# Regrouping the filler work of a fused attention and FFN kernel: full-precision matrix work in four slots, both heads' queries in one, shared banks for transposed blocks

### What is the reference?

```python
# x: 1024 x 512; 32 heads; q latent 192, kv latent 64, nope 128, rope 64
c_q = x @ w_q_down
q_nope, q_rope = heads(c_q @ w_q_up_nope), rope(heads(c_q @ w_q_up_rope))
c_kv, k_rope = x @ w_kv_down, rope(x @ w_k_rope)
q_lat = einsum('bhsd,hdr->bhsr', q_nope, wuk)
scores = (q_lat . c_kv + q_rope . k_rope) / sqrt(192)
probs = softmax(where(causal, scores, min))
out = (probs @ c_kv) . wuv, heads joined, @ w_out
x = layernorm(x + out)
x = layernorm(x + ffn(x))   # base product, and 8 low-rank experts, the top 2 mixed by a router
```

### What does the change do?

The full-precision work goes from slots 0 to 5 and 9 to 11 into slots 1 (`fuse_q`, then the whole first half of `attend`), 4 (`fuse_out`, then all six transposes of blocks 0 and 1), 9 and 11. The queries of both heads for one half of the columns are made in one slot, 3 (was 4 and 5) and 12 (was 12 and 13). The last product of a query takes 64 rows for each head instead of 128, head 0 on rows 0 to 63 from `st2`, head 1 on rows 64 to 127 from a new tile `st3` that ScalarE fills with two copies per pair; the product of the two low parts on those rows is dropped. Both heads' transposes of a block share one bank. The ScalarE and VectorE work that belongs to them moves along. The order of GpSimd's work is as it was; it has new counts to wait for only.

```diff
 def slot_jobs(g, u):
...
-    names += ["m"] * (u == 2 and nxt) + ["n"] * (u == 3 and old)
+    names = ["n"] * (u == 4 and old) + names + ["m"] * (u == 1 and nxt)
     if nxt:
-        names += {4: ["a_0"], 5: ["b_0"], 12: ["a_1"], 13: ["b_1"]}.get(u, [])
+        names += {3: ["a_0", "b_0"], 12: ["a_1", "b_1"]}.get(u, [])
...
+    if u == 4 and g < PAIRS:
+        names += ["T_0", "T_1"]
...
-            def query(n, c, h, g):
+            def queries(n, c, g):
...
-                if c == 0 and h == 0:
-                    pe.wait_ge(st_rot_hi, 2 * n + 2)
+                if c == 0:
+                    pe.wait_ge(st_rot_hi, 3 * n + 3)
                     pe.wait_ge(st_rot_lo, 2 * n + 2)
-                    pe.wait_ge(st_lat_hi, 2 * n + 2)
+                    pe.wait_ge(st_lat_hi, 3 * n + 3)
                     pe.wait_ge(st_lat_lo, n + 1)
                     pe.wait_ge(dve_freed, free_at(g, "m"))
...
-                pe.matmul(o, st2[:, n % 2, w], c2_ll[:, s], start=False, stop=True).then_inc(job_done, 1)
+                s, o = half(c), []
+                for h in range(2):
+                    w = slice(h * P, (h + 1) * P)
+                    o.append(open_job(g, query_job(n, c, h)))
+                    pe.matmul(o[h], st1_hi[:, n % 2, w], c1_hi[:, s], start=True, stop=False)
+                    pe.matmul(o[h], st1_hi[:, n % 2, w], c1_lo[:, s], start=False, stop=False)
+                    pe.matmul(o[h], st1_lo[:, n % 2, w], c1_hi[:, s], start=False, stop=False)
+                    pe.matmul(o[h], st2[:, n % 2, w], c2_hh[:, s], start=False, stop=False)
+                pe.matmul(o[0], st2[0:R, n % 2, 0:P], c2_ll[0:R, s], start=False, stop=True).then_inc(job_done, 1)
+                pe.matmul(o[1], st3[R:P, n % 2, :], c2_ll[R:P, s], start=False, stop=True).then_inc(job_done, 1)
...
+            def turn_block(g, i):
+
+                pe.wait_ge(exped, UNITS * g + 2 * i + 2)
+                o = open_job(g, f"T_{i}")
+                for x in range(2 * (i + 1)):
+                    h, j = x // (i + 1), x % (i + 1)
+                    mm = pe.transpose(o[:, x * P:(x + 1) * P], probs(2 * i + h)[:, j * P:(j + 1) * P], id32[:, :])
+                mm.then_inc(job_done, 1)
...
             def filler(g, u):
...
-                if u == 0 and old:
+                if u == 1 and nxt:
+                    fuse_q(g + 1, g)
+                if u == 1 and old:
                     start_attend0(g - 1)
-                    attend(g - 1, 0, 0, 2)
-                if u == 1 and old:
-                    attend(g - 1, 0, 2, 4)
-                if u == 2 and nxt:
-                    fuse_q(g + 1, g)
-                if u == 3 and old:
+                    attend(g - 1, 0, 0, 4)
+                if u == 3 and nxt:
+                    queries(g + 1, 0, g)
+                if u == 4 and old:
                     fuse_out(g - 1, g)
-                if u in (4, 5) and nxt:
-                    query(g + 1, 0, u - 4, g)
+                if u == 4:
+                    turn_block(g, 0)
+                    turn_block(g, 1)
...
                 if u == 9 and old:
                     start_attend1(g - 1, g)
-                    attend(g - 1, 1, 0, 2)
-                if u == 10 and old:
-                    attend(g - 1, 1, 2, 4)
+                    attend(g - 1, 1, 0, 4)
                 if u == 11 and old:
                     attend(g - 1, 1, 4, 8)
-                if u in (12, 13) and nxt:
-                    query(g + 1, 1, u - 12, g)
+                if u == 12 and nxt:
+                    queries(g + 1, 1, g)
...
             def rotary_weights(n):          # ScalarE
                 act.wait_ge(ld_qw, UNF * (n + 1))
                 for st, w in ((st1_hi, wr1), (st2, wr2)):
                     act.activation(rot_cols(st, n), w, ACT.Copy).then_inc(st_rot_hi, 1)
+                act.activation(st3[R:P, n % 2, 0:R], wr2[R:P, R:P], ACT.Copy).then_inc(st_rot_hi, 1)
...
+            def put_down_block(g, i):
+
+                if i == 0 and g >= 1:
+                    act.wait_ge(att_done, 2 * g - 1)
+                o = job(g, f"T_{i}")
+                w = (i + 1) * P
+                act.activation(turned(2 * i, 0), laid(o[:, 0:w], i + 1), ACT.Copy)
+                act.activation(turned(2 * i + 1, 0), laid(o[:, w:2 * w], i + 1), ACT.Copy).then_inc(act_freed, 1)
...
             def extra(g, u):                # ScalarE
...
+                if u == 3 and nxt:
+                    copy_query(g + 1, 0, 0, g)
+                    copy_query(g + 1, 0, 1, g)
                 if u in (4, 5) and nxt:
-                    copy_query(g + 1, 0, u - 4, g)
-                if u in (5, 6) and nxt:
-                    turn_query(g + 1, 0, u - 5)
+                    turn_query(g + 1, 0, u - 4)
...
-                if u in (12, 13) and nxt:
-                    copy_query(g + 1, 1, u - 12, g)
+                if u == 12 and nxt:
+                    copy_query(g + 1, 1, 0, g)
+                    copy_query(g + 1, 1, 1, g)
                 if u in (13, 14) and nxt:
                     turn_query(g + 1, 1, u - 13)
```

More of the change, by code:

```diff
@@ L86, in slot_jobs @@
     pair, unit = turned_in(g, u)
-    names = [f"t{unit}_{c}" for c in range(pieces(unit))] if pair >= 0 and not far(pair, unit) else []
+    own = pair >= 0 and unit >= NEAR and not far(pair, unit)
+    names = [f"t{unit}_{c}" for c in range(pieces(unit))] if own else []
     nxt, old = g + 1 < PAIRS, g >= 1
     if g == 0:
-        names += {0: ["A_1"], 1: ["B_1"], 3: ["v_0", "v_1"]}.get(u, [])
-    names += ["m"] * (u == 2 and nxt) + ["n"] * (u == 3 and old)
+        names = {0: ["A_1", "B_1"], 4: ["v_0", "v_1"]}.get(u, []) + names
+    names = ["n"] * (u == 4 and old) + names + ["m"] * (u == 1 and nxt)
     if nxt:
-        names += {4: ["a_0"], 5: ["b_0"], 12: ["a_1"], 13: ["b_1"]}.get(u, [])
+        names += {3: ["a_0", "b_0"], 12: ["a_1", "b_1"]}.get(u, [])
     if old:
         names += {6: ["o_0"], 7: ["o_1"], 8: ["o_2"], 14: ["o_3"], 15: ["o_4", "o_5", "o_6", "o_7"]}.get(u, [])
+    if u == 4 and g < PAIRS:
+        names += ["T_0", "T_1"]
     return names
@@ L104, in evictor @@
 def evictor(name):
+    if name[0] == "T":
+        return "act"
     if name[0] == "t":
@@ L153, in turned_at @@
 def turned_at(pair, unit):
+    if unit < NEAR:
+        return done_at(pair, f"T_{block_of(unit)}")
     return done_at(pair if unit < UNITS - LAG else pair + 1, f"t{unit}_{pieces(unit) - 1}")
@@ L196, in build @@
         st2 = sb("st2", [P, 2, ST_W], F32R)
+        st3 = sb("st3", [P, 2, P], F32R)
         y = sb("y", [P, T, D])
@@ L200, in build @@
         id32 = sb("id32", [P, P])
-        id16 = sb("id16", [P, P], BF16)
-        causal16 = sb("causal16", [P, P], BF16)
         low_col = sb("low_col", [P, UNITS])
@@ L205, in build @@
         inv_col = sb("inv_col", [P, 2, 32])
-        inv_row = sb("inv_row", [32, 2, P])
+        inv_row = sb("inv_row", [32, P])
         rank_sb = sb("rank_sb", [P, T, NE])
@@ L239, in build @@
         key_raw_sb = y[:, 0:2, :].rearrange("p i d -> p (i d)")
+        id16, causal16 = (y[:, 4, R * x:R * x + R].bitcast(BF16) for x in range(2))
         key_swp = y[:, 2:4, :].rearrange("p i d -> p (i d)")
@@ L454, in write_inverse @@
                 sp.wait_ge(inv_ready, 2 * n + c + 1)
-                sp.dma_start(inv_dram[c, :, :].rearrange("h (i p) -> (h i) p", p=P), inv_row[0:8, c, :]
+                sp.dma_start(inv_dram[c, :, :].rearrange("h (i p) -> (h i) p", p=P), inv_row[0:8, :]
                              ).then_inc(inv_written, 16)
@@ L473, in _ @@
             sp.dma_start(xT_sb[:, :, half(1)], xT[:, :, half(1)]).then_inc(ld_x1, 16)
-            sp.dma_start(id16[:, :], ident16).then_inc(ld_id, 16)
-            sp.dma_start(causal16[:, :], mask16).then_inc(ld_id, 16)
+            sp.dma_start(id16, ident16).then_inc(ld_id, 16)
+            sp.dma_start(causal16, mask16).then_inc(ld_id, 16)
             sp.dma_start(id32[:, :], ident).then_inc(ld_id, 16)
             sp.wait_ge(st_rot_lo, 2)
+            sp.wait_ge(st_rot_hi, 3)
             sp.wait_ge(job_done, done_at(None, "m"))
@@ L494, in _ @@
                     sp.wait_ge(st_rot_lo, 2 * PAIRS)
+                    sp.wait_ge(st_rot_hi, 3 * PAIRS)
                     sp.wait_ge(job_done, done_at(g - 1, "m"))
@@ L502, in _ @@
                     sp.wait_ge(st_rot_lo, 2 * (g + 1) + 2)
+                    sp.wait_ge(st_rot_hi, 3 * (g + 1) + 3)
                     sp.wait_ge(job_done, done_at(g, "m"))
@@ L550, in fuse_q @@
                 mm.then_inc(job_done, 1)
-            def query(n, c, h, g):
-                if n == 0 and h == 0:
+            def queries(n, c, g):
+                if n == 0:
                     pe.wait_ge(c_hi_set, 2 * c + 2)
                     pe.wait_ge(dve_freed, free_at(None, f"cq{c}_1"))
-                if c == 0 and h == 0:
-                    pe.wait_ge(st_rot_hi, 2 * n + 2)
+                if c == 0:
+                    pe.wait_ge(st_rot_hi, 3 * n + 3)
```

(78 more changed lines are left out.)

### What does the profiler show before the change?

How to read it: one execution, slowest core, us unless ns; L and a number is a source line. 1 busy time by engine, 2 the same in 40 slices (tenths; PEclk the granted TensorE clock), 3 DMA queues, 4 the chain that set the end, 5 groups by cost and what they waited for, 6 DMA issues and landing times.

```text
span 684.2 us, 11062 instructions
## 1 busy us (share of the span) xinstructions
PE 650.9 (95%) x3215; PEld 443.6 (65%) x3215; DVE 546.6 (80%) x1209; ACT 468.4 (68%) x1008; POOL 436.2 (64%) x390
## 2 busy tenths in 40 slices
PE   7977999999999999999999999999999999978995
PEld 3565666676767676767666676666666766544874
DVE  1598788888888888888888888888888888858665
ACT  2368777685858586868677777868595858555524
POOL 1007959686777868595959595868777686403551
PEclk9999999999999999999999999999999999999999
DMA  8466748375655657484837483747566554851003
GB/s 305 128 182 157 181 105 193 113 181 154 164 170 141 193 133 192 117 207 109 210 98 206 108 195 107 190 136 181 152 153 182 139 156 122 236 131 33 1 1 123
DMA packets 91514, 102.37 MB, mean 150 GB/s; under 512 B 13888, under 2 KB 74688, under 8 KB 91200
## 3 DMA queue, kind: packets, MB, share of 16 engines
q1 hardware_dynamic: 85696, 93.81, 52.1%
q10 hardware_dynamic: 5760, 7.87, 3.9%
HBM read 35.83 MB, written 2.23 MB: 56 GB/s over the span
## 4 chain that ended last, share of the span: by engine, by line
PE 65%; POOL 10%; DMA 6%; ACT 6%; issue 5%; DVE 5%; SPq 3%; ACTq 0%; POOLq 0%; DVEq 0%
PE bank_ps L606 15%; PE bank_ps L583 9%; PE bank_ps L585 7%; PE bank_ps L587 7%; DMA swp<-raw 4%; POOL raw L1085 3%; POOL swp L1081 3%; POOL raw L1082 3%; PE bank_ps L629 3%; PE bank_ps L630 3%; PE bank_ps L631 3%; PE bank_ps L723 2%; SPq L451 2%; PE bank_ps L564 2%; ACT far_sb L912 1%
## 5 line engine op out<-in xcount | busy, mean ns | idle before, releaser
L1209 DVE CUSTOM_DVE_ANT_0 bank_ps<-bank_ps,maskrow 128x128 f32<-128x128 f32 (+7 forms) x256 | 194.9, 762 | 79.0 <-PE bank_ps L587 77.6
L912 ACT ACTIVATE far_sb<-bank_ps,low_col 128x1024 f32<-128x1024 f32 (+3 forms) x128 | 121.7, 951 | 89.9 <-DVE low_col L1209 89.9
L606 PE MATMUL bank_ps<-turned,values 128*64 128x512 f32 (+3 forms) x768 | 142.8, 501 | 2.0 <-ACT turned L928 2.0
L583 PE MATMUL bank_ps<-key_hi,q_hi 128*128 128x512 f32 (+5 forms) x384 | 123.5, 376 | 10.2 <-ACT far_sb L912 5.7
L1227 DVE STREAM_TRANSPOSE far_sb<-far_sb 128x1024 f32<-128x1024 f32 (+3 forms) x124 | 127.8, 1040 | 0.5
L583 PEld LDWEIGHTS bank_ps<-key_hi,q_hi 128*128 128x128 f32 x384 | 66.4, 189 | 80.3 <-issue 53.2
L1081 POOL TENSOR_TENSOR swp<-swp,cos_sin 64x512 f32<-64x512 f32 x60 | 77.1, 1285 | 60.8 <-DMA swp<-raw 55.8
L585 PE MATMUL bank_ps<-key_lo,q_hi 128*128 128x512 f32 (+5 forms) x384 | 111.1, 343 | 0.0
L587 PE MATMUL bank_ps<-key_hi,q_lo 128*128 128x512 f32 (+5 forms) x384 | 110.8, 343 | 0.0
L1092 POOL TENSOR_TENSOR q_lo<-raw,q_hi 128x512 fp32r<-128x512 f32 x60 | 76.5, 1286 | 47.1 <-ACT q_hi L867 45.7
L606 PEld LDWEIGHTS bank_ps<-turned,values 128*64 128x64 f32 x768 | 48.6, 137 | 68.6 <-issue 61.8
(11 more groups left out here) (166 smaller groups left out, 1103.8 us busy)
## 6 DMA issues: line engine op xcount, KB each, us to landing
turned<-far_sb SPq DMA_DIRECT2D x192, 128.0 KB, 2.9
turned<-far_sb SPq DMA_DIRECT2D x180, 96.0 KB, 2.2
turned<-far_first SPq DMA_DIRECT2D x192, 56.0 KB, 2.3
qw_sb<-in_qw SPq DMA_DIRECT2D x16, 576.0 KB, 4.3
ow_sb<-in_ow SPq DMA_DIRECT2D x16, 576.0 KB, 6.2
att<-inv_rows SPq DMA_DIRECT2D x64, 128.0 KB, 3.2
swp<-raw ACTq DMA_DIRECT2D x120, 64.0 KB, 2.6
y<-in_x SPq DMA_DIRECT2D x1, 2048.0 KB, 12.2
```

Source lines behind the costliest of these rows:

```text
L583: pe.matmul(o, q_hi[:, h, qs], key_hi[:, h, keys], start=True, stop=False)
L606: mm = pe.matmul(bank_ps[R * h:R * h + R, ATT_BANK, s:], values[:, j, :], turned_keys(c, h, j), start=(j == 0), stop=(j == 4 * c + 3))
L912: act.activation(o, scores, ACT.Exp, scale=-1.0, bias=low_col[:, u:u + 1], accum_out=sum_col[:, u // 8, column(u):column(u) + 1]).then_inc ...
L1209: dve.tensor_tensor_reduce(out=o, in0=o, in1=maskrow[:, S - width(u):], scale=-SCALE, scalar=BIG, op0=ALU.add, op1=ALU.min, accum_out=low_ ...
```

### How fast was the old version?

| | |
|---|---|
| median of 3 runs | 686.65 us (686.44 to 687.31) |
| profiled execution: time, span | 686.05 us, 684.2 us |
| PE busy | 650.9 us (95%) |
| PE weight loads busy | 443.6 us (65%) |
| DVE busy | 546.6 us (80%) |
| ACT busy | 468.4 us (68%) |
| POOL busy | 436.2 us (64%) |
| mean granted TensorE clock | 0.988 |
| chain that ended last | PE 65%, POOL 10%, DMA 6%, ACT 6%, issue 5%, DVE 5% |

### What was predicted before the run?

TensorE bounds the kernel before; afterwards GpSimd's chain (17.6, perhaps 18.3 us) plus 20.0 us makes the period 37.6 to 38.3 us: 21 to 31 us more over 14 pairs, less 1 to 2. Forecast 708 us, between 682 and 720.

### Did it help?

Slower: a run takes 7.7% more time than it did.

The changed kernel takes 739.15 us (735.94 to 741.08, 4 runs) against 686.55 us (684.5 to 687.31, 4 runs) for the kernel before: ratio 1.0767, 95% interval 1.0731 to 1.0802, 52.6 us slower. The profiled execution has a span of 737.4 us, against 684.2.

What follows compares the result with a forecast made beforehand.

Steps and rivals of the forecast that it cites:

- Slower, because the queries move against GpSimd's chain: Queries now in slot 3 wait about 3 us for GpSimd's rotary weights, the chain from slot 12 staying 17.6, perhaps 18.3.
- The sum from the queries to the next slot 12: TensorE's steps from the queries through score 4, fuse_out, transposes, score 5 and slot 8 up to slot 12: 20.0 us.
- TensorE's work 2 us less per pair: On TensorE, five full-precision visits fewer per pair save 1.6 us; two last query products side by side give 2 x 0.23.
- The kernel without waits: Whole kernel by TensorE's saved work alone: a pair takes about 34.0 us, the kernel 655 us.
- A small saving in the first and last pairs: In the first and last pairs, 1 to 2 us saved, taken off the 21 to 31 us lost over 14 pairs.

### Why the prediction had the side right and the size wrong

**The main cause.** TensorE's new order needs queries, weights and exponentials earlier than ScalarE, VectorE and GpSimd deliver them in their own fixed orders, so TensorE waits: its idle time went from 33.3 to 70.3 us. That it is the order, and not TensorE's work, is shown by runs that left TensorE's program alone. With GpSimd's rotary weights made earlier and VectorE's low parts of the fused weights made behind two ready transposes, the changed kernel took 718.05 us instead of 739.15; with two more moves of ScalarE's copies, 703.34 us. That is 35.8 of the 52.6 us. The late part of the change (slots 9 to 13), put on the kernel before by itself, took 687.35 us, ratio 1.0014 (0.9998 to 1.003), so the loss does not come without the rest of the change. But the late part brings a wait of 0.89 us before the score of slot 15, which there only took up what TensorE saved; the changed kernel has 0.73 us of it, and its share of the loss is not shown.

**Slower, because the queries move against GpSimd's chain: right, but only one half of it.** The prediction said that the queries in slot 3 would wait some 3 us for the rotary weights, since the chain from slot 12 over swap, ropes and weights stays as long. It stayed 17.86 us (17.6 to 18.3 forecast), and 1.45 us of idle time before the queries end with GpSimd. The wait is half of the forecast because TensorE itself came late: from slot 12 to the end of the score of slot 3 it took 16.4 us (337.94 to 354.35), not 14.5, 0.73 of it the wait before slot 15. That the kernel before had no slack there is shown too: four small operations more on GpSimd, 1.45 us in each period on an engine that is 64% busy, made the period 1.43 us longer and the kernel 18.5 us slower. But this wait taken away alone, by early rotary weights in the changed kernel, gave 2.6 us (736.53 us), and the period at full clock stayed 39.66 us. The step that failed is the silent one, that no other engine would be late. VectorE stood idle 2.88 us per pair for ScalarE's copies of the fused weights, because the change had put the low parts made from them ahead of two transposes, a scaling and the mask of slot 2. Mended alone, this gave 4.2 us (734.92 us, period at full clock 38.77 us); both mended gave 21.1 us (period 38.2 us). Two loops ran side by side, the one over VectorE 0.9 us longer than the one over GpSimd, and the prediction followed the shorter. The Trainium skill, Perfetto Trace Analysis, section Tensor Engine Instruction, says that ScalarE, VectorE and GpSimd are strict first-in, first-out queues; VectorE's 2.88 us with two ready transposes behind it agrees.

**The sum from the queries to the next slot 12: 20.0 us forecast, 21.81 measured.** This is the term of the sum that was mis-sized, by 1.81 us. With VectorE's low parts behind the ready transposes and GpSimd's weights early it was 20.95 us (268.75 to 289.70), so 0.86 of the 1.81 is VectorE's lateness and 0.95 is not. The queries took 2.46 us instead of 2.1, the score of slot 4 0.72 instead of 0.5, fuse_out up to the transposes 1.22 instead of 1.1. The stretch from slot 6 to slot 8 took 3.80 instead of 2.8 us (322.01 to 325.81), of which 0.28 is a recorded wait for an exponential before the score of slot 7; with both mended it still took 3.40 (274.18 to 277.58). The 2.8 had been taken over from the kernel before, where ScalarE did not have the transposed blocks and both query copies in front of these exponentials; that this makes the rest is likely and not shown. So the period became 39.67 and not 37.6 to 38.3 us.

**TensorE's work 2 us less per pair: wrong.** The prediction counted five visits to the full-precision work fewer at 0.33 us each and 0.46 us for the two query products with 64 rows. The visit saved in slots 9 and 10 is there: slots 9 to 11 take 9.98 us (318.26 to 328.24, in the run with both mended) against 10.33 (301.54 to 311.87). The 64-row products saved nothing, see below. fuse_q, now followed by attend, takes 0.98 us from its start to the next instead of 0.82. TensorE's busy time per period at full clock is 36.79 us against 35.99, and 35.8 to 36.2 in the version with the fewest waits: no saving of 2 us can be read from it. The kernel without waits, put at 655 us, would by 2.06 us less in each of 14 pairs be 658.

**A small saving in the first and last pairs: wrong.** The stretches before and behind the 13 steady periods lost 3.4 and 5.2 us. In the first one both kernels wait for VectorE's low part `st_lo` (2.07 us after, 2.13 before), so that is not the loss. The queries behind that wait came 2.2 us sooner than before, and the period from them to the next ones took 40.83 us (38.19 to 79.02) against 35.17 (40.43 to 75.60), with a granted clock of 0.79 against 0.91. What of it is clock and what is waiting was not separated.

**Range.** 682 to 720 us was built from one loop of a fixed length. What put 739.15 outside it is the second loop, the GpSimd loop's own length (38.77 us once VectorE is mended, against 37.6 to 38.3 forecast), the 8.6 us lost where 1 to 2 were to be saved, and some 3 us of lower clock. That the second loop is not all of it shows in the kernel with VectorE mended alone: 734.92 us, and still some 727 by an estimate in which its five periods at low clock (40.3 to 40.6 us) are counted at 38.77.

**What stays open.** The version with all four moves is still 17 us slower than the kernel before (1.0248). Its period is 37.1 us against 36.1. Its waits before slot 15 (0.65 us) and slot 7 (0.27 us) are of the same kind and about as long as that difference, but that they make up the rest was not tried.

### What carries over to other kernels?

Where every engine runs a fixed order, an order is a set of loops, and their lengths, not busy shares, set the period: before moving work on the busiest engine, follow every input of the moved instruction back for one full round and note by how much each one is early. Work that is moved from ahead of a join to behind it lengthens the loop even if nothing was added. When one wait is taken away and the time stays, look for a second loop of the same length and cut both before giving up the theory; and put an operation that waits for another engine behind the ready work in its queue.

### What did the runs show of the hardware?

**Two 64-row products side by side were no faster than two of 128 rows.** The timeline of the version with all four moves, the end of the queries:

```profile
303.06 0.39 PE L580 MATMUL bank_ps<-c_hh,st 128*128 128x512 f32 x1
303.38 0.50 PE L581 MATMUL bank_ps<-c_ll,st 64*128 64x512 f32 x1
303.38 0.49 PE L582 MATMUL bank_ps<-c_ll,st 64*128 64x512 f32 x1
303.81 0.44 PE L597 MATMUL bank_ps<-key_hi,q_hi 128*128 128x384 f32 x1
```

Both start at once, on different rows and in different banks, but the next matmul starts 0.43 us later, and the pair itself starts 0.32 us behind the one before it. Two products with 128 rows take 0.23 us each from start to start. So from the product ahead of the pair to the one behind it are 0.75 us, where three starts with 128 rows would be 0.69.

The Trainium skill, TensorE: Matmul & The Clock Gate, Part 3, says that matmuls in distinct row groups run at the same time, with starts about 4 ns apart, and gives 3.07 times the speed for four tiles of 32 rows. The starts here, 0.01 us apart or less, agree with that; the time to the next matmul does not, for two float32r products of 64 rows and 512 columns. Why was not tried.

**The clock can fall after a short wait.** In the changed kernel, right behind the wait of 1.45 us that ends at 355.80, the granted clock was 0.57 of full speed for 4 us (356 to 360 us), most of it at the lower of the two levels, 1.2 GHz, and matmuls that start 0.23 us apart at 2.4 GHz started 0.42 us apart. That period took 40.33 us instead of 39.67. The same wait at 316.13 left the clock at 1.00, so it is not the wait's length alone. With the wait at 0.88 us (early rotary weights) all 13 steady periods had a clock of 1.00. So did all 13 of the kernel before with the extra work on GpSimd, though TensorE stood idle 1.47 to 1.61 us before each pair's first query; one of them:

```profile
339.51:377.06 37.55, 36.02 (x182) 24.65 (x183) 30.86 (x68) 27.20 (x60) 28.22 (x29) 1.00 0.58 148
```

What tells these waits apart was not tried.
